# Key differences and their positive part for one query pair in the block maxima of a cross-attention kernel

## The edit

The kernel also projects the difference of the last two key blocks of 512 (with a negated copy of the key weights), splits and stores it as a fourteenth key group, and loads it for each head as 512 more columns of the key operand. For the last pair of query tiles, TensorE multiplies the queries with these differences in slot 24 of the head before, in the ring of the exponentials' scores; ScalarE takes their positive part into SBUF. VectorE then adds the scores of the last block to it and takes the maximum in the same instruction, one for each of the two query tiles, which stands for the maximum over both blocks: max(a, b) = b + relu(a - b). The heads from 1 on so have 51 units instead of 52. Head 0 keeps its 52 plain units. The first eleven blocks are 488 (one 496) keys wide and the last two 512, where before they were 492 (the last 496).

```diff
-    MAXB = NB * TA
-    UNITS = MAXB // 2
+    PB = NB - 2
+    DW = MB
+    RELU = (3,)
+    D_AT = (24,)
+    ND = 2 * len(RELU)
+    UNITS0 = NB * TA // 2
+    UNITS = UNITS0 - len(RELU)
+    LEFT_COL, B_COL = NB - 1, NB
     AHEAD = 12
-    NE = 2 * NT
+    NR = 2 * NT + ND
...
+    def ring(h, j, hf=0):
+
+        return h * NR + 2 * j + hf + (2 * len([c for c in D_AT if c < j]) if h < H - 1 else 0)
+
+    def ring_d(h, i, g):
+
+        return ring(h, D_AT[i], 2) + g
+
+    def units_before(h):
+
+        return h * UNITS + (UNITS0 - UNITS if h else 0)
+
+    TAIL = ([(PB + b, c, False) for c in range(TA // 2) if c not in RELU for b in range(2)]
+            + [(PB + 1, c, True) for c in RELU])
+
+    def unit_of(h, u):
+
+        return (u // 4, u % 4, False) if h == 0 or u < 4 * PB else TAIL[u - 4 * PB]
+
+    def relu_used(h, i):
+
+        return units_before(h) + UNITS - len(RELU) + i + 1
 
     def chunk(c):
-        return EDGES[c], EDGES[c + 1] - EDGES[c]
+        return (EDGES[c], EDGES[c + 1] - EDGES[c]) if c < NC else (NM, DW)
 
     def max_block(kb):
 
-        step = NM // NB // 4 * 4
-        return kb * step, step if kb < NB - 1 else NM - kb * step
+        if kb >= PB:
+            return NM - (NB - kb) * DW, DW
+        step = (NM - 2 * DW) // PB // 4 * 4
+        return kb * step, step if kb < PB - 1 else NM - 2 * DW - kb * step
 
     def chunk_of(kb):
         return next(c for c in range(NC) if EDGES[c + 1] >= sum(max_block(kb)))
...
+        relu_d = space1[:, 2 * FC * T + 2 * MB:2 * FC * T + 2 * MB + ND * DW].rearrange("p (i n) -> p i n", i=ND)
...
+            for gi in range(NB + 1):
                 n0, w = group(gi)
                 c, o = gi // 2, (gi % 2) * MB
+                if gi == NB - 3:
+                    pool.wait_ge(S["w_in"], 4 * 16)
+                    g.tensor_scalar(kw_neg[:, :], kw_sb[:, :], -1.0, 0.0, ALU.mult, ALU.add).then_inc(S["kw_neg_ready"], 1)
...
+                        act.wait_ge(st_done, ring(h, j, hf) + 1)
                         if hf == 0:
                             act.wait_ge(pv_done, h * PAIRS + (j - PR) // 2 + 1 + PVC)
-                        s.activation(probs[:, j % PR, hf * HALF:(hf + 1) * HALF], ST[:, st_bank(h, j, hf), :],
+                        s.activation(probs[:, j % PR, hf * HALF:(hf + 1) * HALF], ST[:, ring(h, j, hf) % 3, :],
                                      ACT.Exp).then_inc(exp_done, 1)
+                    if j in D_AT:
+                        i = D_AT.index(j)
+                        if h >= 1:
+                            act.wait_ge(mx_done, relu_used(h, i))
+                        for gg in range(2):
+                            n = ring_d(h, i, gg)
+                            act.wait_ge(st_done, n + 1)
+                            s.activation(relu_d[:, 2 * i + gg, :], ST[:, n % 3, 0:DW],
+                                         ACT.Relu).then_inc(exp_done, 1)
...
-                kb, c = u // 4, u % 4
+                kb, c, relu = unit_of(h, u)
                 w = max_block(kb)[1]
-                dve.wait_ge(mb_done, h * UNITS + u + 1)
-                v.tensor_reduce(blockmax_v[par][:, c, kb, :], MU[:, u % 2 * 2:u % 2 * 2 + 2, 0:w], axis=AX.X,
-                                op=ALU.max).then_inc(mx_done, 1)
+                n = units_before(h) + u
+                dve.wait_ge(mb_done, n + 1)
+                if not relu:
+                    v.tensor_reduce(blockmax_v[par][:, c, kb if kb <= PB else B_COL, :], MU[:, n % 2 * 2:n % 2 * 2 + 2, 0:w],
+                                    axis=AX.X, op=ALU.max).then_inc(mx_done, 1)
+                    return
+                i = RELU.index(c)
+                dve.wait_ge(exp_done, ring_d(h - 1, i, 1) + 1)
+                for gg in range(2):
+                    a = gg * (TA // 2) + c
+                    ins = v.tensor_tensor_reduce(relu_d[:, 2 * i + gg, :], MU[:, n % 2 * 2 + gg, 0:w],
+                                                 relu_d[:, 2 * i + gg, :], 1.0, -3.0e38, ALU.add, ALU.max,
+                                                 blockmax[par][:, a, PB:PB + 1])
+                ins.then_inc(mx_done, 1)
 
             def max_final(par, h):
...
+            v.memset(blockmax[1][:, :, B_COL:B_COL + 1], -3.0e38)
             max_unit(1, 1, 0)
             max_final(0, 0)
+            dve.wait_ge(nm_ready, 1)
+            v.memset(blockmax[0][:, :, B_COL:B_COL + 1], -3.0e38)
...
+                if gi == NB:
+                    pe.wait_ge(S["kw_neg_ready"], 1)
+                    p.matmul(SCB[:, 1 + gi % 2, 0:w], kw_sb[:, :], kn_t[:, (NB - 2) % KNR, 0:w], start=True, stop=False)
+                    p.matmul(SCB[:, 1 + gi % 2, 0:w], kw_neg[:, :], kn_t[:, (NB - 1) % KNR, 0:w],
+                             start=False, stop=True).then_inc(S["k_ps"], 1)
+                    return
...
+            def differences(par, h, i):
+
+                if i == 0:
+                    pe.wait_ge(k_loaded[par][NC], (h + par) * 32)
+                for g in range(2):
+                    rows = slice(KR * g, KR * (g + 1))
+                    n = ring_d(h - 1, i, g)
+                    pe.wait_ge(exp_done, n - 2)
+                    p.matmul(ST[:, n % 3, 0:DW], q_max[par][rows, :].rearrange("r (p c) -> r c p", c=TA // 2)[:, RELU[i], :],
+                             k_op[par][rows, NM:NM + DW], start=True, stop=True).then_inc(st_done, 1)
...
+                    if slot in D_AT:
+                        differences(1 - par, h + 1, D_AT.index(slot))
```

More of the change, by code:

```diff
@@ L70, in xattn_ffn @@
     DG = 2
-    ONES = 640
+    ONES = 768
     TE = EARLY * GT
@@ L104, in group, with tiles @@
     def group(g):
-        return g * MB, min(MB, NM - g * MB)
+        return (NM - (NB - g) * DW, DW) if g >= PB else (g * MB, min(MB, NM - 2 * DW - g * MB))
+    def tiles(g):
+        return range(group(g)[0] // 128, sum(group(g)) // 128)
     q_parts = nc.dram_tensor("q_parts", (H, KR - QR, T), bf16, kind="Internal").ap()
@@ L112, in xattn_ffn @@
     m_parts = nc.dram_tensor("m_parts", (2, 2, T), bf16, kind="Internal").ap()
-    k_parts = nc.dram_tensor("k_parts", (H, DH, 3, NM), bf16, kind="Internal").ap()
+    k_parts = nc.dram_tensor("k_parts", (H, DH, 3, NM + DW), bf16, kind="Internal").ap()
     ctx = ExitStack()
@@ L127, in xattn_ffn @@
         x_sb = sb("x_sb", [128, TA, D])
-        k_op = [sb(f"k_op{i}", [128, NM], bf16) for i in range(2)]
+        k_op = [sb(f"k_op{i}", [128, NM + DW], bf16) for i in range(2)]
         q_exp = [sb(f"q_exp{i}", [128, HALF], bf16) for i in range(2)]
@@ L185, in xattn_ffn @@
         vw_sb = sb("vw_sb", [128, D])
+        kw_neg = sb("kw_neg", [128, D])
         qw_sb = sb("qw_sb", [D, D])
@@ L240, in xattn_ffn @@
                  "v_ps v_ready q_stored lt_ps lt_ready lk_ps lk_ready lv_ps lv_ready lrep_ready "
-                 "ls_ps ls_copied ls_ready prep_ps prep_ready "
+                 "kw_neg_ready ls_ps ls_copied ls_ready prep_ps prep_ready "
                  "lz_ready lp_ready lpt_ps lpt_ready y_ps y_sum var1_done sd1_done "
@@ L245, in xattn_ffn @@
         S = {n: sem(n) for n in names}
-        k_loaded = [[sem(f"k_loaded{i}_{c}") for c in range(NC)] for i in range(2)]
+        k_loaded = [[sem(f"k_loaded{i}_{c}") for c in range(NC + 1)] for i in range(2)]
         y_stored = [sem(f"y_stored{i}") for i in range(2)]
@@ L309, in _ @@
                     sp.dma_start(k_op[i][KR * gg:KR * gg + QR, :].rearrange("r (b n) -> r b n", n=ONES),
-                                 ones_t[:, :].unsqueeze(1).to_broadcast([QR, NM // ONES, ONES])).then_inc(S["ones_in"], 16)
+                                 ones_t[:, :].unsqueeze(1).to_broadcast([QR, (NM + DW) // ONES, ONES])).then_inc(S["ones_in"], 16)
             q_rows = q_parts[:, 0:6 * DH, :].rearrange("h (d j b) t -> h d j b t", j=3, b=2)
@@ L373, in _ @@
                     store_k(1)
-                if gi + 2 < NB:
+                if gi + 2 <= NB:
                     store_k(gi + 2)
@@ L382, in _ @@
                 load_chunk(1, 1, c)
+            sp.wait_ge(kg_stored[NB % 2], 16 * (NB // 2 + 1))
+            load_chunk(1, 1, NC)
             def load_ffn():
@@ L415, in head_loads @@
             def head_loads(h, par, more):
-                sp.wait_ge(st_done, h * NE + 2)
+                sp.wait_ge(st_done, ring(h, 0, 2))
                 if more:
@@ L427, in head_loads @@
                     if more:
-                        sp.wait_ge(st_done, h * NE + 2 * (EDGES[c + 1] // 128))
+                        sp.wait_ge(st_done, ring(h, EDGES[c + 1] // 128 - 1, 2))
                         load_k(par, h + 2, *chunk(c), k_loaded[par][c])
+                        if c == 0:
+                            load_chunk(par, h + 2, NC)
             def store_sums(h, par):
@@ L524, in ctx_norm @@
                 pool.wait_ge(S["cstat_ready"], 1 + (gi >= DS))
-                for j in range(gi * GT, min(gi * GT + DG, NT)):
+                for j in tiles(gi)[:DG]:
```

(67 more changed lines are left out.)

5 lines of the change are left out of this document (1 added, 4 removed).

## The program it belongs to

```python
x = x + _L0_xattn_ref(_layernorm(x, axis=-1), ctx_768, ...)
...
xn = _layernorm(x, ln_g, ln_b)
xfn = _layernorm(xf, tln_g, tln_b)
q = (xn @ q_w + q_b).reshape(B, T, H, dh)
k = (xfn @ k_w + k_b).reshape(B, N, H, dh)
v = (xfn @ v_w + v_b).reshape(B, N, H, dh)
att = jnp.einsum('bthd,bnhd->btnh', q, k) / np.float32(np.sqrt(dh))
w = jax.nn.softmax(att, axis=2)
y = jnp.einsum('btnh,bnhd->bthd', w, v).reshape(B, T, D)
```

## The kernel as it stood

| | before |
|---|---|
| median of 3 runs | 1131.03 us (1129.89 to 1131.89) |
| profiled execution | 1129.79 us, span 1128.1 us, mean granted clock 0.98 |
| TensorE matmul busy | 1066.6 us, 95% |
| VectorE busy | 1006.9 us, 89% |
| ScalarE busy | 948.6 us, 84% |
| GpSimd busy | 99.6 us, 9% |
| chain of waits, by engine | VectorE 72%, TensorE 22%, ScalarE 3%, issue 2% |
| chain, line 970 (maxima) | 71% |

### One profiled run, no edit

One profiled execution on the slowest core, in us unless ns is written; L12 is line 12 of the kernel. 1 busy time (PEld: TensorE's weight loads), 2 busy tenths in 40 slices (PEclk: granted clock), 3 DMA queues, 4 the chain that ended last, 5 costly groups with the idle time before them and its releaser, 6 DMA issues.

```text
span 1128.1 us, 25302 instructions
## 1 busy us (share of the span) xinstructions
PE 1066.6 (95%) x10329; PEld 371.1 (33%) x10329; DVE 1006.9 (89%) x1122; ACT 948.6 (84%) x1760; POOL 99.6 (9%) x174
## 2 busy tenths in 40 slices
PE   3985999999999999999999999999999999999998
PEld 1541232323232323232323232222223232344466
DVE  7799999999999999999999999999999999213643
ACT  3760999999999999999999999999999999987521
POOL 6760000000000000000000000000000000000232
PEclk9796999999999999999999999999999999999999
DMA  5342006010101010101010101010102010200000
GB/s 167 126 124 66 18 18 110 18 47 18 47 18 47 19 47 18 48 18 47 18 47 17 48 18 47 18 47 18 48 17 47 18 35 1 48 1 1 1 1 19
DMA packets 43000, 43.31 MB, mean 38 GB/s; under 512 B 23100, under 2 KB 35242, under 8 KB 42756
## 3 DMA queue, kind: packets, MB, share of 16 engines
q1 hardware_dynamic: 41931, 41.63, 14.4%
q10 hardware_dynamic: 952, 0.07, 0.1%
HBM read 32.82 MB, written 8.45 MB: 37 GB/s over the span
## 4 chain that ended last, share of the span: by engine, by line
DVE 72%; PE 22%; ACT 3%; issue 2%; DMA 0%; ACTq 0%; DVEq 0%
DVE space L970 71%; PE AC L1359 4%; PE PS L1346 3%; PE PS L1582 2%; PE AC L1465 2%; PE PS L1282 2%; PE PS L1451 2%; PE PS L1607 1%; ACT probs L736 1%; PE PS L1595 1%; PE PS L1542 1%; PE PS L1227 1%; DVE space L881 0%; ACT probs L791 0%; DMA x_sb<-in_x 0%
## 5 line engine op out<-in xcount | busy, mean ns | idle before, releaser
L970 DVE TENSOR_REDUCE space<-PS 128x2 f32<-128x984 f32 (+1 forms) x832 | 912.9, 1177 | 8.9 <-PE PS L1282 8.9
L736 ACT ACTIVATE probs<-PS 128x512 f32<-128x512 f32 x1500 | 811.8, 596 | 42.1 <-PE PS L1346 31.7
L1359 PE MATMUL AC<-probs,v_head 128*32 128x256 f32 x6000 | 476.1, 391 | 0.0
L1282 PE MATMUL PS<-k_op,q_max 64*128 64x492 bf16 (+1 forms) x1664 | 319.9, 377 | 28.0 <-DVE space L970 27.6
L1346 PE MATMUL PS<-q_exp,k_op 64*128 64x512 bf16 x1500 | 300.8, 388 | 8.3 <-ACT probs L736 8.3
L1359 PEld LDWEIGHTS AC<-probs,v_head 128*32 128x32 f32 x6000 | 119.5, 108 | 239.2 <-issue 131.2
L1346 PEld LDWEIGHTS PS<-q_exp,k_op 64*128 64x128 bf16 x1500 | 74.8, 93 | 317.7 <-ACT probs L736 306.0
L1282 PEld LDWEIGHTS PS<-k_op,q_max 64*128 64x128 bf16 x1664 | 95.5, 109 | 87.7 <-DVE space L970 56.4
L791 ACT ACTIVATE probs<-PS 128x512 f32<-128x512 f32 x100 | 53.0, 600 | 12.3 <-PE PS L1451 11.9
L571 POOL TENSOR_TENSOR mparts_all<-negmax,zero 128x8 bf16<-128x8 f32 x16 | 3.2, 201 | 629.6 <-DVE negmax L979 629.6
L819 ACT ACTIVATE k_op<-k_op 128x512 f32<-128x512 f32 x16 | 10.0, 628 | 31.7 <-DVE k_op L1162 31.7
(11 more groups left out here) (196 smaller groups left out, 431.6 us busy)
## 6 DMA issues: line engine op xcount, KB each, us to landing
k_op<-k_parts SPq DMA_DIRECT2D x30, 312.0 KB
k_op<-k_parts SPq DMA_DIRECT2D x30, 192.0 KB
k_parts<-space SPq DMA_DIRECT2D x12, 384.0 KB, 2.9
k_op<-k_parts SPq DMA_DIRECT2D x30, 96.0 KB
q_exp<-q_parts SPq DMA_DIRECT2D x34, 56.0 KB
q_parts<-space SPq DMA_DIRECT2D x7, 256.0 KB, 3.1
q_max<-q_parts SPq DMA_DIRECT2D x32, 56.0 KB
space<-in_ctx SPq DMA_DIRECT2D x1, 1632.0 KB, 7.8
```

The lines of the kernel that those rows point to most:

```text
L736: s.activation(probs[:, j % PR, hf * HALF:(hf + 1) * HALF], ST[:, st_bank(h, j, hf), :], ACT.Exp).then_inc(exp_done, 1)
L970: v.tensor_reduce(blockmax_v[par][:, c, kb, :], MU[:, u % 2 * 2:u % 2 * 2 + 2, 0:w], axis=AX.X, op=ALU.max).then_inc(mx_done, 1)
L1282: ins = p.matmul(MU[:, u % 2 * 2 + g, 0:w], q_max[par][rows, :].rearrange("r (p c) -> r c p", c=TA // 2)[:, c, :], k_op[par][rows, n0:n0 + ...
L1359: ins = p.matmul(AC[32 * q:32 * q + VW, c0:c1], v_head[par][:, j, :], probs[:, j % PR, hf * HALF + c0:hf * HALF + c1], start=(k == 0 and p ...
```

## Expected

VectorE was taken to bound the 57.4 us head period, with ScalarE hardly looser. Two activations (1.10 us) less a 0.6 us wait gave 1138 us; 0.3 off each period left +0.2, +3 us: 1134 us, range 1122 to 1145.

## Measured

Slower: a run takes 0.61% more time than it did.

| | before | after |
|---|---|---|
| median | 1131.46 us (8 runs) | 1138.66 us (8 runs) |
| ratio, 95% interval | | 1.0061 (1.0050 to 1.0072) |
| profiled span | 1128.1 us | 1137.5 us |
| first of the 16 shift rows (`negmax`) | 102.5 us | 106.7 us |
| 3rd to 16th `negmax` | 216.9 to 961.9 us | 221.9 to 971.2 us |

The kernel became 7.2 us slower, 0.6%. The two profiled executions differ by 9.4 us: 4.2 lie ahead of the first shift row, 5.1 in the fifteen periods behind it, and 0.1 at the end. (`negmax` is the last step of a head's maximum and is run once per head, so its starts are a good ruler.)

The account below looks back on a forecast made before the run.

Parts of the forecast that it names:

- VectorE's relief: Head periods, last query pair: two reductions become one fused unit, 1.05 to 1.1 us less per head; VectorE would need 56.3 us.
- ScalarE's added 1.10 us, less the 0.6 of a wait that goes: Head period on ScalarE: two more activations, minus the wait at the second doubled slot; 0.5 us growth, +7 us over fifteen.
- Part of the 0.97 should still shrink ... I take 0.3 off each period: ScalarE's 0.97 us wait at slot 0: VectorE's slack shortens it by 0.3 us, leaving +0.2 per period, +3 us, 1134.
- the forecast's first sum: Fifteen head periods, all else unchanged: each grows by 1.10 - 0.6 = 0.5 us, +7 us, 1138 us in total.
- The other side: Head periods: VectorE's slack removes ScalarE's 0.97 us wait altogether, period 56.9 us, 1124 us; a faster kernel was given 0.32.

## Afterwards

### Why the prediction was right on direction and range, and where its sum was wrong

The forecast was 1134 us, range 1122 to 1145, slower more likely than faster (0.48 to 0.32); measured were 1138.66 us, 0.61% slower (0.50 to 0.72). Direction and range held. The loss is more than twice the 3 us of the forecast: part of it lies in the head periods, where one term was too large, and part in the first stage, for which the forecast had nothing.

**Main cause.** A head period of 57.31 us became 57.64. The fused add-and-maximum on VectorE, with the key blocks and the key group that it needs, takes 0.81 us off: with all of the change but the pair of positive parts and their products, the period was 56.50 us. The pair puts 1.14 us on. Fifteen periods make 5 of the 7.2 us; the rest is lost in the first stage. Between kernels with plain units instead of the fused one the pair cost much the same: 57.48 us without it, 58.56 with it.

**VectorE's relief: right.** The forecast was 1.05 to 1.1 us per head, by equal cost per value of a two-operand operation and a reduction. The fused unit takes 1.22 us for both tiles, about 1.05 less than two reductions (an estimate from their pitch of 1.09 us at 984 values). Put in alone it shortened the period by 0.98 us, from 57.48 to 56.50, and that kernel, whose maxima leave out the positive part, took 1122.73 us, 0.7% less than the one before.

**ScalarE's added 1.10 us, less the 0.6 of a wait that goes: right in size, and the important insight, but the price is that of the ring of score banks and not of ScalarE's own pace.** The added pair cost 1.08 us of the period when added alone. ScalarE waited for about 2 us per head, but not where the pair was put. With 51 units for 50 slots only slot 0 still holds two units; the other doubled slot did go, and ScalarE's wait of 0.59 us there with it. From the wait behind slot 0 to the next wait at slot 0 a head took 51.23 us before and 51.70 after, 0.47 more where the forecast has 0.5. The forecast read 0.548 us as ScalarE's pitch. It is the pitch of exponentials that wait for their products in a ring of three banks: the two positive parts, whose products were ready, took only 0.97 us from start to start, 0.49 each. The pair cost two turns of the ring and not 0.97 us, so the price came out right, though for a reason that the forecast did not name. One positive part took 594 ns, and one exponential of the same shape 596.

**"Part of the 0.97 should still shrink ... I take 0.3 off each period": wrong, mis-sized.** ScalarE's wait at slot 0 went from 0.97 to 0.86 us, 0.1 and not 0.3. So the period grew by 0.33 us and not by 0.2, which makes 2 of the 4.7 us by which the forecast was short. VectorE did stand still, for 1.07 us at the slot of the pair, as the forecast says, but this is not what keeps the wait at slot 0: in the kernel without the pair VectorE did not stand still there, and ScalarE still waited for 0.85 us. VectorE's slack does not reach slot 0 either way. Why it does not is not shown: only two buffers lie between TensorE and VectorE, and no run here had more of them. With the pair ahead of the maximum units of slot 0, where the wait was, the period was 57.32 us, 0.32 shorter, and the kernel took 1133.63 us: it is the place, as well as the amount, that costs.

**What the sum left out.** The forecast counted nothing for the new block widths. Put alone into the kernel before they cost 2.3 us, 0.20% (0.10 to 0.29), and 0.17 us of each period, with the same number of scores and units: VectorE's stretch with the eight wide units grew by 0.27 us, the stretch of narrow ones shrank by 0.14, and a wait grew by 0.04. In the changed kernel this is probably no further term: ScalarE's run behind the pair had its activations 0.551 us apart there, 0.550 before and 0.556 with the widths alone. No run has the fused unit with even widths, so this is argued.

Nor did the forecast count anything for the first stage, where the profiled execution lost 4.2 us. There the maxima of head 0 share TensorE's order with the projections, and the group of 256 keys is no longer the last one but the eleventh, so that the last groups have full value projections. In the kernel with widths and new cut alone the last two took 2.0 us each, with a granted clock of 0.50 (TensorE was busy for 6.1 of the ten microseconds ahead), where the same products took 1.16 us with a clock of 1.00. In the changed kernel's profile one took 2.01 us at 0.50, from 92.31 us, and the next, from 97.61, took 1.16 at 1.00. Widths and new cut together cost 0.40% (0.24 to 0.56), about 2 us beyond the widths' share, though the two intervals just overlap; 1.1 us of this can be seen as VectorE's waits at the last two value projections. The extra key group's product, splits and loads come on top with an amount that the runs do not resolve (0.53% for all three, 0.37 to 0.69). In the two profiles the first shift row moved from 102.5 to 106.7 us, but in other kernels with the same groups it was at 104.9 us (all units plain), 105.2 (pair in slot 0) and 105.8 (pair and plain units), and with the widths alone at 101.1.

That the forecast's first sum, 1138 us before the 0.3 was taken off, is so near the measured time is luck: its growth of 0.5 us per period was too large and its zero for the first stage too small.

**The other side.** A faster kernel by full use of VectorE's slack (1124 us) would have needed ScalarE's wait at slot 0 to vanish. It did not: 0.86 us remained, 0.85 without any pair, and with the pair put right there two waits of 0.33 and 0.38 us.

### What to carry to other kernels

Here VectorE and ScalarE both take their input from TensorE, through rings of two and three buffers, and moving 1.0 us of work per period from one to the other for 1.1 us was a loss (57.48 to 57.64 us), although the receiver waited for 2.1 us per period: ask where in the period its idle time stands, and put the work there (0.32 us less with the pair in slot 0). Ask also which of its waits go when the other engine is relieved: the fused unit alone took ScalarE's waits from 2.1 us per period (26.7 in thirteen with the key group and plain units) to 1.4 (18.0). And compare an even pitch of instructions with a place where their inputs lie ready, before you take it for the engine's own pace (here 0.55 us against 0.49). Last, run the preparation of a change (other tile widths, an extra operand, a reordered first stage) alone: here it cost 0.53% by itself, nearly as much as the whole change, while the fused unit on top of it, with nothing to pay for its second operand, would have gained 0.7% on the kernel before.

### What the runs showed of the hardware

A VectorE add with a maximum over its result (512 values, one operand in PSUM, one in SBUF) took 683 ns and is followed by a separate row of 83 ns (DVE_READ_ACCUMULATOR2_ANT); from start to start it took 0.61 us, so that row cost nothing visible.

Activations of 512 values from PSUM took 0.59 to 0.60 us each; they started 0.49 us apart where their inputs were ready (551.16 to 552.13 us), and 0.55 us apart on average where each pair waited for its products.

Costs on the two engines added up almost exactly (1.08 or 1.14 us for the pair, 0.98 or 0.92 saved by the fused unit), which I had not expected of engines that are coupled in nearly every slot (640 waits of TensorE's weight loads for ScalarE in thirteen periods).
